# Scan stretch of a graph kernel: rectifier and masks two rounds ahead, whole rounds as pieces

### What is the reference?

```python
out = concatenate([x[row], edge_attr], axis=1)      # [200000, 128]
h = out @ W1a + b1a                                 # hidden 128
h = relu(_bn(h, g1a, be1a))                         # batch norm over all edges
out = h @ W2a + b2a
out = segment_sum(out, col, num_segments=12500)     # col = dst, sorted
```

### Which lines change?

ScalarE rectifies and TensorE makes masks two rounds ahead instead of one. Each rectifier, pair sum, scan and copy is one instruction for a whole round in place of two. The eight PSUM banks become one tensor, so that a scan or a copy can span two banks. There are four pair-sum tiles in place of two (the two new ones in `work`), and four mask rows in place of two, loaded on the semaphore of z. On VectorE the pair sum of round k+1 stands ahead of the scan of round k, and the DMA queue stores the sums of round k-1 after it has issued the loads of round k+4. `in_fours`, `used` and `freed` are unchanged.

```diff
-        bank = [ctx.enter_context(nc.psum_tensor(f"bank{k}", [P, B], f32)) for k in range(8)]
+        banks = ctx.enter_context(nc.psum_tensor("banks", [P, 8 * B], f32))
+        bank = [banks[:, k * B:(k + 1) * B] for k in range(8)]
...
-        go_on = [work[0:1, 2 * CE + 512 + b * CE // 4:2 * CE + 512 + (b + 1) * CE // 4].bitcast(bf16) for b in range(2)]
+        go_on = [work[0:1, C * Q * 6 + CE + k * CE // 4:C * Q * 6 + CE + (k + 1) * CE // 4].bitcast(bf16) for k in range(4)]
...
-        def load_go(sp, c, b):
-            sp.dma_start(go_on[b], mask_rows[c]).then_inc(s_go[b], 16)
+        def load_go(sp, c, k):
+            sp.dma_start(go_on[k], mask_rows[c]).then_inc(s_zl[k], 16)
...
-        pair_sum = [big[:, 4 * CE + b * CE // 2:4 * CE + (b + 1) * CE // 2] for b in range(2)]
+        pair_sum = [tile[:, at + b * CE // 2:at + (b + 1) * CE // 2] for tile, at in ((big, 4 * CE), (work, CE)) for b in range(2)]
+        assert 2 * CE <= C * Q * 6 + CE
...
+        def left(t, k):
+
+            return 4 * TURNS + LEFT - 1 - (4 * t + k) if isinstance(t, int) else 4
+
+        def mask_bank(k):
+            return banks[:, k % 2 * 2 * B:(k % 2 + 1) * 2 * B]
+
+        def turned_bank(k):
+            return banks[:, (4 + k % 2 * 2) * B:(6 + k % 2 * 2) * B]
...
+                for k in range(4):
+                    load_go(sp, k, k)
                 for b in range(2):
                     sp.wait_ge(s_zs[b], 16 * (C // 2))
 
+                def store_sums(t, k):
+                    sp.wait_ge(s_uc, chunk(t, k))
+                    sp.dma_start(sum_table[1:EP // 2 + 1, :].rearrange("(c p k) d -> c p (k d)", p=P, k=J // 2)[t * 4 + k],
+                                 sum_out[k % 2]).then_inc(s_us[k % 2], 16)
+
                 def turn(t, ks):
                     for k in ks:
-                        b = k % 2
-                        last = isinstance(t, int) and t == TURNS
-                        if not last:
-                            if not (isinstance(t, int) and t == TURNS - 1 and k >= LEFT):
-                                sp.wait_ge(s_add, halves(t, k))
-                                load_z(sp, t * 4 + (k + 4), k)
-                            sp.wait_ge(s_m, halves(t, k))
-                            load_go(sp, t * 4 + (k + 2), b)
-                        sp.wait_ge(s_uc, halves(t, k))
-                        sp.dma_start(sum_table[1:EP // 2 + 1, :].rearrange("(c p k) d -> c p (k d)", p=P, k=J // 2)[t * 4 + k],
-                                     sum_out[b]).then_inc(s_us[b], 16)
+                        if left(t, k) >= 4:
+                            sp.wait_ge(s_add, chunk(t, k))
+                            load_z(sp, t * 4 + (k + 4), k)
+                            sp.wait_ge(s_m, chunk(t, k))
+                            load_go(sp, t * 4 + (k + 4), k)
+                        if k > 0:
+                            store_sums(t, k - 1)
+                        elif not (isinstance(t, int) and t == 0):
+                            store_sums(t - 1, 3)
 
                 turn(0, range(4))
                 with sp.Fori(1, TURNS - 1) as t:
                     turn(t, range(4))
                 turn(TURNS - 1, range(4))
                 turn(TURNS, range(LEFT))
+                store_sums(TURNS, LEFT - 1)
...
                 def rectified(t, k):
-                    act.wait_ge(s_zl[k], t * 16 + 16)
-                    for h in range(2):
-                        part = z_in[k][:, h * CE // 2:(h + 1) * CE // 2]
-                        nc.scalar.activation(part, part, ACT.Relu, bias=shift, scale=scale).then_inc(s_r, 1)
+                    act.wait_ge(s_zl[k], t * 32 + 32)
+                    nc.scalar.activation(z_in[k], z_in[k], ACT.Relu, bias=shift, scale=scale).then_inc(s_r, 1)
 
                 def copied(t, k):
-                    b = k % 2
                     if isinstance(t, int) and t == 0 and k < 2:
-                        act.wait_ge(s_zrs[b], 16 * (C // 2))
-                    freed(act, s_us[b], used(t, k) * 16)
-                    for q in range(2):
-                        act.wait_ge(s_u, halves(t, k, q + 1))
-                        nc.scalar.copy(sum_out[b][:, q * B:(q + 1) * B], bank[4 + b * 2 + q][:, :]).then_inc(s_uc, 1)
+                        act.wait_ge(s_zrs[k], 16 * (C // 2))
+                    freed(act, s_us[k % 2], used(t, k) * 16)
+                    act.wait_ge(s_u, chunk(t, k))
+                    nc.scalar.copy(sum_out[k % 2], turned_bank(k)).then_inc(s_uc, 1)
 
                 def turn(t, ks):
                     for k in ks:
-                        if not is_last(t, k):
-                            rectified(*following(t, k))
+                        if left(t, k) >= 2:
+                            rectified(*following(t, k, 2))
                         copied(t, k)
 
                 rectified(0, 0)
+                rectified(0, 1)
                 in_fours(act, turn)
...
                 def masks(t, k):
-                    b = k % 2
-                    pe.wait_ge(s_go[b], used(t, k) * 16 + 16)
-                    freed(pe, s_sn, halves_before(t, k, 2))
+                    pe.wait_ge(s_zl[k], t * 32 + 32)
+                    freed(pe, s_sn, chunk_before(t, k, 2))
                     for h in range(2):
-                        nc.tensor.matmul(bank[2 * b + h][:, :], ones_row[:, :], go_on[b][:, h * HALF:(h + 1) * HALF],
-                                         start=True, stop=True).then_inc(s_m, 1)
+                        last = nc.tensor.matmul(mask_bank(k)[:, h * B:(h + 1) * B], ones_row[:, :],
+                                                go_on[k][:, h * B:(h + 1) * B], start=True, stop=True)
+                    last.then_inc(s_m, 1)
 
                 def turn(t, ks):
                     for k in ks:
-                        b = k % 2
-                        if not is_last(t, k):
-                            masks(*following(t, k))
-                        pe.wait_ge(s_sn, halves(t, k))
-                        freed(pe, s_uc, halves_before(t, k, 2))
-                        by_place = run_sum[b].rearrange("f (e i) -> f i e", i=J // 2)
+                        if left(t, k) >= 2:
+                            masks(*following(t, k, 2))
+                        pe.wait_ge(s_sn, chunk(t, k))
+                        freed(pe, s_uc, chunk_before(t, k, 2))
+                        by_place = run_sum[k % 2].rearrange("f (e i) -> f i e", i=J // 2)
                         for i in range(J // 2):
-                            last = nc.tensor.transpose(bank[4 + b * 2 + i // 4][:, (i % 4) * P:(i % 4 + 1) * P],
-                                                       by_place[:, i, :], ident[:, :])
-                            if i % 4 == 3:
-                                last.then_inc(s_u, 1)
+                            last = nc.tensor.transpose(turned_bank(k)[:, i * P:(i + 1) * P], by_place[:, i, :], ident[:, :])
+                        last.then_inc(s_u, 1)
 
                 masks(0, 0)
+                masks(0, 1)
                 in_fours(pe, turn)
...
+                    dve.wait_ge(s_zrs[b], 16 * (C // 2))
                 V(nc.vector.memset(run_sum[1][:, CE // 2 - 1:CE // 2], 0.0))
 
-                def added(t, k, h):
-                    dve.wait_ge(s_r, halves(t, k, h + 1))
-                    pairs = z_in[k][:, h * CE // 2:(h + 1) * CE // 2].rearrange("f (i two) -> f i two", two=2)
-                    nc.vector.tensor_tensor(pair_sum[k % 2][:, h * HALF:(h + 1) * HALF], pairs[:, :, 0], pairs[:, :, 1],
-                                            ALU.add).then_inc(s_add, 1)
-
-                def scanned(t, k, h):
-                    b = k % 2
-                    dve.wait_ge(s_m, halves(t, k, h + 1))
-                    dve.wait_ge(s_add, halves(t, k, h + 1))
-                    if h == 0:
-                        freed(dve, s_u, halves_before(t, k, 2))
-                        freed(dve, s_sn, halves_before(t, k, 1))
-                        last = run_sum[1 - b][:, CE // 2 - 1:CE // 2]
-                    else:
-                        dve.wait_ge(s_sn, halves(t, k, 1))
-                        last = run_sum[b][:, HALF - 1:HALF]
-                    nc.vector.tensor_tensor_scan(run_sum[b][:, h * HALF:(h + 1) * HALF], bank[2 * b + h][:, :],
-                                                 pair_sum[b][:, h * HALF:(h + 1) * HALF], last,
+                def added(t, k):
+                    dve.wait_ge(s_r, chunk(t, k))
+                    freed(dve, s_sn, chunk_before(t, k, 4))
+                    pairs = z_in[k].rearrange("f (i two) -> f i two", two=2)
+                    nc.vector.tensor_tensor(pair_sum[k], pairs[:, :, 0], pairs[:, :, 1], ALU.add).then_inc(s_add, 1)
+
+                def scanned(t, k):
+                    dve.wait_ge(s_m, chunk(t, k))
+                    dve.wait_ge(s_add, chunk(t, k))
+                    freed(dve, s_u, chunk_before(t, k, 2))
```

(45 more changed lines are left out.)

### Where does the old version spend its time?

How to read it: one execution, slowest core, us unless ns; L and a number is a source line. 1 busy time by engine, 2 the same in 40 slices (tenths; PEclk the granted TensorE clock), 3 DMA queues, 4 the chain that set the end, 5 groups by cost and what they waited for, 6 DMA issues and landing times. The chain is left out here.

```text
span 4949.5 us, 51893 instructions
## 1 busy us (share of the span) xinstructions
PE 2727.6 (55%) x13018; PEld 1776.6 (36%) x13018; DVE 2274.7 (46%) x7137; ACT 1668.3 (34%) x3497; POOL 3277.2 (66%) x3445
## 2 busy tenths in 40 slices
PE   4444344433444434207777777777777776555557
PEld 3433344333444333103333333333333333232235
DVE  6666666666666666552211222222221123666653
ACT  4223322223322233213333333333333333565633
POOL 3777777777777777667777777777777775700043
PEclk7666666666666666558888888888888887555567
DMA  3222222222222222224454444454444445977731
GB/s 80 65 53 53 53 53 57 53 53 53 53 57 53 53 53 53 54 50 128 135 136 131 128 128 128 130 138 133 129 132 137 133 128 163 319 276 277 274 110 49
DMA packets 412981, 549.21 MB, mean 111 GB/s; under 512 B 292001, under 2 KB 292834, under 8 KB 387744
## 3 DMA queue, kind: packets, MB, share of 16 engines
q1 hardware_dynamic: 302832, 428.95, 26.8%
q0 software_dynamic: 109824, 120.01, 11.8%
q10 hardware_dynamic: 304, 0.03, 0.0%
HBM read 280.11 MB, written 268.62 MB: 111 GB/s over the span
## 5 line engine op out<-in xcount | busy, mean ns | idle before, releaser
L271 POOL DMA_INDIRECT work<-node_table,idx x1568 | 1485.2, 947 | 541.3 <-issue 466.5
L271 POOL DMA_INDIRECT big<-h_table,idx x1568 | 1483.0, 946 | 494.9 <-issue 471.8
L704 PE MATMUL bank<-tgt_n,big 128*128 128x98 f32 x3136 | 613.5, 386 | 906.1 <-ACT big L569 906.1
L1138 DVE BATCH_NORM_STATS2 work<-bank 128x512 f32 (+1 forms) x392 | 274.0, 699 | 1445.2 <-PE bank L1034 1445.1
L704 PEld LDWEIGHTS bank<-tgt_n,big 128*128 128x128 f32 x3136 | 597.2, 297 | 922.9 <-ACT big L569 922.9
L1087 ACT COPY big<-bank 128x512 f32<-128x512 f32 x392 | 404.9, 1033 | 805.2 <-PE bank L1038 805.2
L1025 PE MATMUL bank<-ident,big 128*128 128x128 f32 x1568 | 282.8, 324 | 650.5 <-DMA big<-h_table,idx 649.7
L653 DVE SCALAR_TENSOR_TENSOR work<-work,expo 128x65 f32<-128x65 f32 x1568 | 454.2, 290 | 74.9 <-ACT work L580 1.7
L575 ACT ACTIVATE expo<-expd 128x32 f32<-128x32 f32 x98 | 22.5, 229 | 1365.3 <-DVE expd L641 1365.3
L1025 PEld LDWEIGHTS bank<-ident,big 128*128 128x128 f32 x1568 | 204.5, 163 | 755.2 <-DMA big<-h_table,idx 632.3
L1034 PE MATMUL bank<-big,w1a 128*128 128x512 f32 x784 | 460.1, 672 | 10.0 <-ACT big L1082 10.0
(11 more groups left out here) (224 smaller groups left out, 3164.4 us busy)
## 6 DMA issues: line engine op xcount, KB each, us to landing
z_store<-big SPq DMA_DIRECT2D x98, 1024.0 KB, 4.1
big<-z_store SPq DMA_DIRECT2D x98, 1024.0 KB, 5.5
att_sums<-work SPq DMA_DIRECT2D x98, 528.0 KB
even_table<-work SPq DMA_DIRECT2D x98, 512.0 KB, 5.6
sum_table<-work SPq DMA_DIRECT2D x98, 512.0 KB, 2.9
big<-in_edge_attr_dram SPq DMA_DIRECT2D x97, 512.0 KB
work<-node_table,idx POOLq DMA_INDIRECT x1568
big<-h_table,idx POOLq DMA_INDIRECT x1568
```

What stands on the lines that cost most here:

```text
L271: nc.gpsimd.indirect_dma_start(tile, None, table_, bass.IndirectOffsetOnAxis(ap=idx[b][:, i:i + 1], axis=0)).then_inc(signal, 16)
L704: last = nc.tensor.matmul(scores_of(j), hot_t[:, j * P:(j + 1) * P], tgt_n[:, :], start=True, stop=True)
L1138: nc.vector.bn_stats(bn[:, n(q)], bank[2 + q % 2][:, :]).then_inc(s_zb[b], 1)
```

### How long did it take before?

| | |
|---|---|
| time, median of 3 | 4952.72 us (4951.99 to 4954.52) |
| the profiled execution | 4951.24 us, span 4949.5 us |
| half scans | 196, the first starts at 4189.1 us, the last at 4744.7 us |
| first pair sum | 4186.4 us |
| last stores of the even rows landed (first gather starts) | 4189.8 us |
| gathers beside the scan stretch | 4189.8 to about 4330 us |
| TensorE granted clock in the scan stretch | 0.50 of full speed |

### What was predicted before the run?

A ring of waits, no saturated engine, was taken to bound the scan rounds. Gains of 36 us (72 rounds) and 8 us (26 rounds), less 2 and 1 us, net 41 us: about 4912 us, between 4890 and 4934.

### What happened to the run time?

The kernel now needs 1.7% less time.

The kernel after takes 4865.56 us (median of four executions, 4863.31 to 4872.16) against 4952.51 us before: a ratio of 0.9826, with a 95% interval of 0.9809 to 0.9843, or 87 us less. The profiled execution took 4872.16 us, its span is 4870.3 us.

The account below looks back on a forecast made before the run.

Parts of the forecast that it names:

- nothing is saturated and a ring of waits sets the round: Scan stretch before: VectorE busy 63.4 us of 100, no engine full; waits from rectifier half to next rectifier take 5.70 us.
- the new ring spans two rounds: Scan stretch after: rectifying k+2 before copying k makes the chain of waits close over two rounds, 5.2 us a round.
- the masks are a link: TensorE masks of k+2 reuse the bank scan k reads and precede transposes k: 1.03 us now in series.
- The length of the ring: Scan stretch after: pieces of 10.0 us plus 0.4 us give 10.4 us for two rounds, 5.2 us a round.
- six handovers: Passing from one instruction to the next in the two-round chain of waits: 0.4 us added to 10.0 us.
- the 26 rounds beside the gathers: First 150 us of the scan stretch: DMA share 0.92 already, so 5.4 us a round, gaining 8 us.
- the addition for the DMA: Rounds beside the gathers: given 5.4 us instead of 5.2 because the DMA share there was already 0.92.
- the start would cost 2 us: Start of the scan stretch: VectorE waits once for the last row stores, 2 us lost.
- the longer fill and drain: Both ends of the scan stretch: whole pieces lengthen them by another 1 us.
- the clock would not change: TensorE's clock, at 0.50 of full speed throughout (1.2 GHz), was expected to stay there.
- The slower way: Shared DMA the real limit: quiet rounds stay 5.7 us, gather rounds rise to 6.0, 4964 us; chance of slower 0.05.

### Why the prediction had the mechanism and missed the size

The kernel came out 87 us faster; the prediction said 41 us (4912 us, range 4890 to 4934), so the time lies below its range.

**Main cause.** In the kernel before, a ring of waits closed on every round: rectifier half, pair sum, scan, transposes, copy, next rectifier, 5.72 us. The change lets it close on every second round, because ScalarE rectifies two rounds ahead. A longer ring, 9.61 us, is so shared by two rounds: 4.80 us each. From the scan of round 0 to that of round 97 it is 463.3 us in place of 554.2, 91 us less. With the rectifier alone put back to one round ahead the kernel took 5327.2 us and 9.6 us a round, so whole pieces without the look-ahead lose. With the new order (the added mask rows and pair-sum tiles with it) but pieces in halves it took 4844.8 us: the order is worth 108 us, and whole pieces give 21 us of that back. How the 108 us divide between the rectifier's look-ahead, that of the masks and the order of pair sum and scan on VectorE is not shown, since no run adds one of them alone.

**That nothing is saturated and a ring of waits sets the round.** Right, before and after: in the stretch without gathers the busiest engine, VectorE, worked 63 us of 100 before and 73 after.

**That the new ring spans two rounds and holds scan, masks, transposes, copy, rectifier and pair sum.** Right, link for link in the timeline. That the masks are a link, because they reuse the bank the scan reads and are queued ahead of the transposes, was right too: with the masks moved behind the transposes the kernel took 4822.5 us, 43 us less, and a round 4.33 us.

**The length of the ring, 10.4 us for two rounds.** This is the step that failed and carries most of the miss: it measured 9.61. The prediction summed estimated busy times to 10.0 us and then added 0.4 us for six handovers. But neighbouring instructions overlap. A copy of 1.01 us delays the next rectifier by 0.90, a pair sum of 1.23 delays the scan by 1.14, two mask products of 1.01 us delay the transposes by 0.94. That cancels the handovers that do cost something (scan end to masks 0.15 us, transposes end to copy 0.04, rectifier end to pair sum 0.04). The six busy times of after (2.34, 1.01, 1.97, 1.01, 2.09, 1.23) sum to 9.65 us, the steps to 9.61; the 0.4 us should have been about nothing. The kernel before could have told: its ring has busy times of 1.24, 0.69, 1.28, 1.97 and 0.59 us, 5.77 together, and steps of 5.70 together. The rest, some 0.35 us, is that whole pieces were taken too long: scan 2.5 for 2.34, rectifier 2.3 for 2.09. Two halves together take longer than one whole (2.37 us for two half rectifiers). At 4.8 in place of 5.2 us a round, over 98 rounds, this step is worth 39 us.

**That the 26 rounds beside the gathers would take 5.4 us, since the DMA share there was 0.92 already.** This failed as well: they took 4.81 us like all others, at a share of 1.00. Of the 0.6 us between the two, 0.4 is the length of the ring again and 0.2 the addition for the DMA, which was worth 5 us in 26 rounds and should have been nothing. The share was taken for a limit. With half of the loaded data left out, and the masks behind the transposes, the share in the quiet stretch fell from 0.97 to 0.74 and the time stayed (4820.9, one execution, against 4822.5 us). The Trainium skill, in "Perfetto Trace Analysis", section "Identifying the Most-Contended Engine", says that for DMA one should use the HBM utilization in place of the occupancy, since 16 DMA engines make occupancy misleading. The runs agree on the occupancy, with 375 GB/s at a share of 1.00 in after and 409 GB/s at 1.02 with the masks moved.

The two steps make 44 of the 47 us by which the rounds gained more than forecast (91 in place of 44); the rest is mainly that the rounds before took 5.72 to 5.75 us, not 5.7.

**That the start would cost 2 us, for a wait of VectorE for the last row stores, and the longer fill and drain 1 us.** The size was nearly right: the way from the aggregation to the first scan grew by 4.4 us, the way from the last round's scan to the last stage by 0.1 us. The wait named was not the last one. The row stores had landed 1.26 us ahead of the first pair sum; it waited for the rectifier, which began 4.1 us later than before, counted from the aggregation, because ScalarE now waits for a mask row too, loaded on the semaphore of z.

**That the clock would not change.** Right, 0.50 of full speed in every window looked at, the level of 1.2 GHz.

**The slower way, loads and stores stretching each other.** The stores did land later (2.9 us before, 5.4 us after), but their slack took it up: in the whole stretch after, one copy waited for a store, 0.6 us.

On whole pieces, the Trainium skill says in the same page, "Perfetto Trace Analysis", section "Optimizing Scalar/DVE Operations", that grouping can improve throughput if the engine is saturated, and that where ScalarE and VectorE are not, but leave gaps on other engines, smaller instructions may let the work finish sooner. VectorE was busy 73 us of 100 in after, and halves were 21 us faster: the trace agrees.

### What carries over to other kernels?

Where no engine is full, find the ring of waits, write down its start-to-start steps, and count over how many rounds it closes; a link issued one round earlier can divide a longer ring by two. Sum steps from start to start, or busy times alone, and do not add handovers on top: in the rings here, handovers and overlaps cancelled to within 0.1 us (9.65 against 9.61, 5.77 against 5.70). Before calling a high DMA share a limit, look whether the loads are ever waited for. In a ring, what counts of a piece is what lies behind the last thing it waits for, so halves can beat a whole that is cheaper in sum, and work that only fills a buffer for later belongs behind the link that others wait for.

### What did the runs show of the hardware?

A DMA share of 1.00 to 1.02 did not stop throughput from growing: 375 GB/s in the kernel after, 409 GB/s in the same window with the masks moved. At 407 to 409 GB/s it began to be felt: between 4280 and 4370 us ten copies waited for a store, 13.8 us in all, and a round took up to 4.38 us against 4.33 with half of the loads left out. In the quiet stretch 365 GB/s were moved with no effect on the pace of the scans, and what rose was the median time to landing of a 512 KB store, from 3.0 us at 242 GB/s to 6.3 us (4400 to 4600 us, same kernel with half and with whole loads). A ScalarE or VectorE instruction behind another on its engine starts about 0.1 us before the other's recorded end (copy 1.01 us long, next rectifier 0.90 us behind its start; pair sum 1.23 and 1.14). Two halves together take longer than one whole: 2.37 against 2.09 us for the rectifier, 2.59 against 2.34 for the scan.
